# Two-layer cross-attention: the last stage's constants made during layer 1's attention, its statistics read from PSUM, and the rows of the maxima sent from SBUF to SBUF

**Profile.** The page is one execution under the profiler, slowest core; times in us unless marked ns, Lnnn a source line. Parts: engine busy times, 40 slices in busy tenths (PEclk is TensorE's granted clock), DMA queues, the critical chain, the costliest instruction groups (busy, mean ns, idle before and its releaser), DMA issues. The chain is left out here.

```text
span 1840.1 us, 39004 instructions
## 1 busy us (share of the span) xinstructions
PE 1626.7 (88%) x14676; PEld 694.6 (38%) x14676; DVE 1426.3 (78%) x1690; ACT 1268.5 (69%) x1864; POOL 246.1 (13%) x596
## 2 busy tenths in 40 slices
PE   6999479899986999289999999999999999999966
PEld 5666134444432443023333333333333333333326
DVE  3777556666634665599999999999999999999928
ACT  2333157677763774068888888888888888888870
POOL 2454301111102021300000000000000000000002
PEclk9999589999997999589999999999999999999998
DMA  5998665545511341212211212212122222221101
GB/s 159 276 279 258 165 149 109 116 106 107 116 40 61 124 134 23 55 37 41 41 40 40 42 41 41 41 41 41 42 42 41 42 42 42 42 42 41 32 24 46
DMA packets 227122, 147.27 MB, mean 80 GB/s; under 512 B 160021, under 2 KB 202133, under 8 KB 226918
## 3 DMA queue, kind: packets, MB, share of 16 engines
q1 hardware_dynamic: 219622, 127.05, 28.7%
q0 software_dynamic: 7296, 17.57, 3.2%
HBM read 103.72 MB, written 36.60 MB: 76 GB/s over the span
## 5 line engine op out<-in xcount | busy, mean ns | idle before, releaser
L1228 ACT ACTIVATE a_probs<-a_psum 128x1024 f32<-128x1024 f32 (+2 forms) x1376 | 1050.6, 806 | 228.6 <-PE a_psum L1121 119.2
L1347 DVE TENSOR_REDUCE a_m_two<-a_psum 128x1 f32<-128x1024 f32 (+1 forms) x768 | 829.8, 1108 | 125.3 <-PE a_psum L1083 117.6
L1083 PE MATMUL a_psum<-a_keys,a_queries 48*128 48x512 bf16 (+2 forms) x2560 | 476.4, 339 | 93.1 <-DVE a_m_two L1347 26.3
L1133 PE MATMUL a_psum<-a_probs,a_values 128*32 128x256 f32 (+1 forms) x8192 | 557.8, 387 | 0.1
L1121 PE MATMUL a_psum<-a_queries,a_keys 50*128 50x512 bf16 (+1 forms) x1664 | 413.9, 384 | 14.2 <-ACT a_probs L1228 3.6
L1351 DVE TENSOR_REDUCE a_m_two<-a_psum 128x2 f32<-128x1024 f32 (+1 forms) x320 | 351.4, 1115 | 43.0 <-PE a_psum L1083 43.0
L1133 PEld LDWEIGHTS a_psum<-a_probs,a_values 128*32 128x32 f32 (+1 forms) x8192 | 211.2, 109 | 257.3 <-issue 168.7
L1083 PEld LDWEIGHTS a_psum<-a_keys,a_queries 48*128 48x128 bf16 (+1 forms) x2560 | 144.5, 95 | 296.3 <-DVE a_m_two L1347 94.5
L1121 PEld LDWEIGHTS a_psum<-a_queries,a_keys 50*128 50x128 bf16 (+1 forms) x1664 | 100.8, 94 | 255.1 <-ACT a_probs L1228 178.7
L1117 PE MATMUL a_psum<-a_queries,a_keys 99*128 99x256 bf16 x768 | 127.0, 281 | 35.6 <-DMA a_queries<-mrows 23.4
L905 POOL COPY a_values<-a_values_in 128x104 f32<-128x104 f32 (+1 forms) x96 | 33.3, 347 | 866.8 <-PE a_psum L1133 829.5
(11 more groups left out here) (120 smaller groups left out, 916.6 us busy)
## 6 DMA issues: line engine op xcount, KB each, us to landing
a_keys<-kp SPq DMA_DIRECT2D x768, 26.0 KB
proj_hT<-in_ctxT SPq DMA_DIRECT2D x16, 800.5 KB, 9.2
mid_mask<-in_mask SPq DMA_DIRECT2D x16, 800.5 KB, 4.3
kp<-proj_pc_k SPq DMA_DIRECT2D x32, 288.0 KB, 4.2
a_keys<-kp SPq DMA_DIRECT2D x32, 288.0 KB
v<-proj_vals POOLq DMA_DIRECT2D x8, 768.0 KB, 4.9
a_keys<-kp SPq DMA_DIRECT2D x32, 192.0 KB
a_queries<-qp SPq DMA_DIRECT2D x32, 192.0 KB
```

The source lines that it names most:

```text
L1083: mm = nc.tensor.matmul(max_psum[:, n % 2, i, at:at + keys_n], queries[slot][r0:r1, j, qb * P:(qb + 1) * P], keys[slot][r0:r1, j % KH, k0: ...
L1133: mm = nc.tensor.matmul(out_psum[32 * j:32 * j + 32, :], values[G % 2][0:rows, fast.FIRST // P + kb, j % KH, :], probs_ring[0:rows, 2 * kb ...
L1228: nc.scalar.activation(probs_ring[0:rows, halves[0]:halves[-1] + 1, :], buf[0:rows, 0:len(halves), :], ACT.Exp).then_inc(probs_ready, 1)
L1347: ins = dve.tensor_reduce(m_two[:, G % 2, jq, at:at + 1], buf, AX.XY, ALU.max)
```

**Old kernel.**

| | us |
|---|---|
| median of 3 runs | 1848.81 (1845.68 to 1854.12) |
| the profiled execution | 1841.83 |
| its span | 1840.1 |
| layer 0's attention, about 220 to 556: PE busy, ACT busy, DVE busy | 293.61, 222.19, 207.94 |
| layer 1's attention, 780 to 1783: PE, ACT, DVE busy | 951.36, 871.36, 919.22 |
| from 1783 to the end, 58 us: PE, ACT, DVE, POOL busy | 30.54, 2.21, 40.06, 15.60 |

**Computes.**

```python
# layer 0
h = concatenate([ctx, x], axis=1)
q = (x @ q_w + q_b).reshape(b, 256, 16, 16)
k, v = split(h @ kv_w + kv_b)
attn = where(mask, einsum(q, k) / 16, -inf)
o = einsum(softmax(attn), v) @ out_w + out_b + x
o = o * rsqrt(mean(o * o) + EPS) * postnorm_w
x1 = gelu(o @ w1 + b1) @ w2 + b2 + x
# layer 1
q, k, v = x1 @ Wq + bq, ctx @ Wk + bk, ctx @ Wv + bv
attn = softmax(einsum(q, k) / sqrt(8) + mask1)
y = einsum(attn, v) @ Wo + bo + x1
out = (y - mean(y)) * rsqrt(var(y) + EPS) * gamma + beta
```

**Modification.**

- `finish`'s weights, bias, gamma and beta are loaded at the start of layer 1's attention. Its constants (`chosen`, the identity) are made on GpSimd after GpSimd's last work of that stage, and there the output bias is added to `x_T`. The first half of the sums is loaded and inverted in layer 1's last batch; the second half in `finish`, at its second pair of tiles.
- `finish` takes the statistics of a tile from PSUM. ScalarE writes the normalised tile from PSUM with scale and bias; the work goes by pairs of tiles.
- The turned maxima go from `m_turned` to the rows of the queries' tile, in 2 (layer 0) or 4 (layer 1) transfers, issued ahead of the previous group's stores.
- The middle stage makes `chosen` in four parts, and the wait for its last query stores is in layer 1's attention, after the first two loads.

```diff
-                def keep_rows(b, G):
-                    sp.wait_ge(m_read, b * NG + G + 1)
...
-                    sp.dma_start(mrows[G % 2].rearrange("c (j p) -> (c j) p", p=P), m_turned[:]).then_inc(m_kept, 16)
-
-                def load_kept(b, G):
+                def send_rows(b, G):
+
                     n = G % SLOTS
-                    sp.wait_ge(m_kept, 16 * (b * NG + G + 1))
...
+                    sp.wait_ge(m_read, b * NG + G + 1)
+                    for c in range(2):
+                        for part in range(M_LOADS // 2):
+                            r, heads = (EXTRA + 1, 4) if L0 else (64 * part + COMBOS * D, 2)
+                            j0 = c * NJ + QB * heads * part
+                            sp.dma_start(queries[n][r + c:r + c + 1, heads * part:heads * part + heads, :].rearrange("c j q -> c (j q)"),
+                                         m_turned[j0:j0 + QB * heads, :]).then_inc(m_in[n], 16)
...
                         if L0 and there(1):
-                            keep_rows(*at(1))
+                            send_rows(*at(1))
                         if G:
                             store(sp, b, G - 1)
                         elif not first:
                             store(sp, b - 1, NG - 1)
-                        if L0 and there(1):
-                            load_kept(*at(1))
...
+                        if not L0 and last and G == NG // 2:
+                            for i in range(2):
+                                sp.wait_ge(stored[i], 16 * STORES * (NG // 2) * (B // 2))
+                            following.load_den(sp, scratch, 0)
...
+                if not L0:
+                    following.prepare(pool, scratch["x_T"])
...
+                    following.invert_den(dve, 0)
...
             def _(pool):
+                selection(pool, chosen[:, 0:HALVES * CB], chosen_set, D0)
                 pool.memset(eps[:], EPS).then_inc(constants, 1)
                 pool.memset(mean_of[:], 1.0 / H).then_inc(constants, 1)
-                selection(pool, chosen, chosen_set, D0)
+                for c in range(1, NCH):
+                    selection(pool, chosen[:, HALVES * CB * c:HALVES * CB * (c + 1)], chosen_set, D0, CB * c)
...
+    def prepare(self, pool, x_T):
+        selection(pool, self.chosen, self.chosen_set, D1)
+        identity(pool, self.ident, self.ident_done)
+        pool.wait_ge(self.loaded, 16 * self.LOADS)
+        for i in range(HALVES):
+            for b in range(B):
+                pool.tensor_scalar(x_T[:, i, b], x_T[:, i, b], self.b_o[:, i:i + 1], None, ALU.add).then_inc(self.x_biased, 1)
...
+                for g in range(NT // QB):
+                    a = slice(g * QB, (g + 1) * QB)
+                    act.wait_ge(eps_added, g + 1)
                     nc.scalar.activation(std[:, a], std[:, a], ACT.Sqrt).then_inc(root, 1)
+                    act.wait_ge(shifted_by, g + 1)
+                    for T in range(g * QB, (g + 1) * QB):
+                        nc.scalar.activation(y[:, T], psum[:, 2 + T % RING, 0:H], ACT.Identity, bias=shift[:, T:T + 1],
+                                             scale=std[:, T:T + 1]).then_inc(normed, 1)
...
-                        dve.tensor_tensor(y[:, T], psum[:, 2 + T % 6, 0:H], b_o[:], ALU.add).then_inc(proj_read, 1)
-                        dve.wait_ge(proj_read, T + 1)
-                        dve.bn_stats(stats[:, T], y[:, T]).then_inc(stat_step, 1)
+                        dve.bn_stats(stats[:, T], psum[:, 2 + T % RING, 0:H]).then_inc(stat_step, 1)
...
-                        dve.tensor_scalar(y[:, T], y[:, T], mean_var[:, T, 0:1], std[:, T:T + 1], ALU.subtract, ALU.mult)\
-                           .then_inc(normed, 1)
...
+                    dve.scalar_tensor_tensor(out=shift[:, a].unsqueeze(2), in0=mean_var[:, a, 0:1], scalar=-1.0, in1=std[:, a].unsqueeze(2),
+                                             op0=ALU.mult, op1=ALU.mult).then_inc(shifted_by, 1)
```

More of the change, by code:

```diff
@@ L159, in all_stored, with late_stored @@
             self.early_stored(eng, i, B // 2)
-            self.late_stored(eng, i, B // 2)
+        self.late_stored(eng)
+    def late_stored(self, eng):
+        for i in range(2):
+            self.others_stored(eng, i, B // 2)
     def sync(self, sp, t, scratch):
@@ L548, in choose, with attention @@
         short()
-def attention(nc, t, scratch, layer, proj=None, following=None):
+def attention(nc, t, scratch, layer, producer, following):
     L0 = layer == 0
@@ L631, in attention @@
         FAST_CONSTS = 6
-        M_LOADS = 1 if L0 else 2
-        mrows = scratch[f"mrows{layer}"]
+        M_LOADS = 2 if L0 else 4
         ROW_STEPS = 2 if L0 else 4
@@ L649, in inputs_stored @@
         def inputs_stored(eng):
-            if proj:
-                for i in range(2):
-                    proj.late_stored(eng, i, B // 2)
+            producer.late_stored(eng)
         def fast_rows(eng, n):
@@ L787, in fast_program @@
                 load_values(0, 1)
[L788 to L791, removed]
+                send_rows(0, 0)
+                following.load(sp, t, scratch["x_T"])
                 def body(b, first, last):
@@ L804, in body @@
                             store(sp, b - 1, NG - 1)
-                        if L0 and there(1):
-                            load_kept(*at(1))
                         if not L0 and there(1):
-                            keep_rows(*at(1))
+                            send_rows(*at(1))
                         if there(2):
                             load_values(*at(2))
-                        if not L0 and there(1):
-                            load_kept(*at(1))
+                        if not L0 and last and G == NG // 2:
+                            for i in range(2):
+                                sp.wait_ge(stored[i], 16 * STORES * (NG // 2) * (B // 2))
+                            following.load_den(sp, scratch, 0)
                 for b in range(B):
@@ L817, in general_program @@
             def general_program():
+                inputs_stored(sp)
+                following.load(sp, t, scratch["x_T"])
                 if L0:
-                    inputs_stored(sp)
-                    following.load(sp, t, scratch["x_T"])
                     rest.sync(sp, t, scratch)
@@ L954, in fast_program @@
                     body(b, b == 0, b == B - 1)
+                if not L0:
+                    following.prepare(pool, scratch["x_T"])
             def general_program():
+                inputs_stored(pool)
                 if L0:
-                    inputs_stored(pool)
                     rest.all_stored(pool)
                 program(general)
+                if not L0:
+                    following.prepare(pool, scratch["x_T"])
             choose(pool, flag, general_program, fast_program)
@@ L1398, in identity, with selection, __init__ @@
                        pattern=[[-1, P]], channel_multiplier=1).then_inc(sem, 1)
-def selection(pool, tile, sem, D):
+def selection(pool, tile, sem, D, first=0):
     heads, D_half = H // D, P // D
-    blocks = P // heads
     c = tile[:].rearrange("p (r i) n -> p r i n", i=HALVES)
+    blocks = c.shape[1]
+    start, made = D * heads * first, 3 * (first // blocks)
     pattern = [[D * heads, blocks], [D * D_half, HALVES], [1, P]]
     pool.memset(tile[:], 1.0).then_inc(sem, 1)
[L1410 to L1413, removed]
+    pool.wait_ge(sem, made + 1)
+    pool.affine_select(out=c, in_=c, compare_op=ALU.is_ge, fill=0.0, base=start, pattern=pattern, channel_multiplier=-D).then_inc(sem, 1)
+    pool.wait_ge(sem, made + 2)
+    pool.affine_select(out=c, in_=c, compare_op=ALU.is_ge, fill=0.0, base=D - 1 - start,
                        pattern=[[-step, n] for step, n in pattern], channel_multiplier=D).then_inc(sem, 1)
 class MiddleInputs:
-    def __init__(self, nc, ctx):
+    def __init__(self, nc, sems, ctx):
         sb = lambda name, shape: ctx.enter_context(nc.sbuf_tensor("mid_" + name, shape, F32))
@@ L1425, in __init__, with queries_stored, late_stored @@
         self.b_o, self.b_2, self.w_n, self.b_q = [sb(name, [P, HALVES]) for name in ("b_o", "b_2", "w_n", "b_q")]
-        self.loaded = ctx.enter_context(nc.semaphore("mid_loaded"))
+        self.loaded = sems.enter_context(nc.semaphore("mid_loaded"))
         self.LOADS = 9 + HALVES
+        self.q_stored = [sems.enter_context(nc.semaphore(f"mid_q_stored{i}")) for i in range(2)]
+        self.q_stored_pool = [sems.enter_context(nc.semaphore(f"mid_q_stored_pool{i}")) for i in range(2)]
+    def queries_stored(self, eng, i, chunks):
+        stores = G1 // 2 * CB
+        eng.wait_ge(self.q_stored[i], 16 * stores * chunks)
+        eng.wait_ge(self.q_stored_pool[i], 16 * stores * chunks)
+    def late_stored(self, eng):
+        for i in range(2):
+            self.queries_stored(eng, i, NCH // 2)
     def load(self, sp, t, xT):
@@ L1479, in middle @@
         b_qs = sb("b_qs", [P, HALVES], F32)
```

(133 more changed lines are left out.)

65 lines of the change are left out of this document (14 added, 51 removed).

**Effect.** The edit saved 2.3% of the run time.

The changed kernel takes 1806.82 us, the median of 4 runs (1805.97 to 1807.59), beside 1848.43 us before (4 runs, 1845.68 to 1854.12): a ratio of 0.9773, with a 95% interval of 0.9752 to 0.9794.

The account below looks back on a forecast made before the run. It took TensorE's wait for rows in layer 0, the last stage's idle start and VectorE, and the middle stage's late first matmul as limits; 16 + 10 + 2 + 1.5, about 30 us off 1848.8, gave 1820 us, 8 in 10 between 1808 and 1836.

Parts of the forecast that it names:

- I count 16 us: Layer 0's attention: of TensorE's 24.7 us wait for the maxima's rows, 16 us becomes time gained.
- some of the freed time would be waited for again at ScalarE: Layer 0's attention: TensorE also waits 77.5 us for ScalarE, so not all the freed row wait is gained.
- The listed wait: Layer 0's attention: TensorE's 24.7 us in 21 waits for the maxima's rows from DRAM, which should vanish.
- one hop and the place ahead of the stores: Layer 0's rows: one hop, ahead of five stores, takes a whole transfer and those stores' issue out of the path.
- The last stage: Final stage: spreading matmuls start about 6 us earlier and 4 us more come behind, 10 us in all.
- The series behind: Last stage from its first tile: VectorE, the limit, loses work to ScalarE but gets half the reciprocal; 4 us gained.
- The middle stage: Between the layers: first matmul starts when a quarter of the 0/1 tile and the sums' reciprocal are ready; 2 us.
- The moved wait for the query stores: Store wait moved behind the first loads: gives 1 to 2 us, summed as 1.5.
- Layer 1: Layer 1's attention: it has no such wait for rows, and gains nothing from the direct rows.
- The feared delay of the keys: Layer 1: small transfers delay SyncE's key loads 0.5 us in each of 64 groups, leaving about 1851 us.

**Why the prediction was too cautious.**

**The main cause was named, its size was not.** The predicted gain rested first on layer 0's attention, where TensorE waited 24.7 us for the rows of the maxima, which its second score matmul reads: sending them directly from SBUF to SBUF and ahead of the stores was to remove the wait, and 16 us of it were to be gained. This stretch became 22.6 us shorter, the largest part of the 35.7 us by which the traces differ. With the way through DRAM put back in the old order, and all the rest of the change kept, the gain was gone: 1827.9 us against 1806.8, and layer 0's stretch 335.5 us long against 312.4.

**The step that failed is "I count 16 us", and its ground, that some of the freed time would be waited for again at ScalarE.** The term measured 22.6 us. TensorE's wait for ScalarE was not a second limit that would take time back. It was in part the echo of the late rows: late scores left ScalarE idle, and its late exponentials then held TensorE. With the rows' own wait, TensorE's wait for ScalarE fell from 77.5 to 46.6 us and ScalarE's for the scores from 100.8 to 74.5; with the old way of the rows put back they were 80.1 and 100.8.

**The listed wait was the wrong measure, in both directions.** It was to vanish, but of the 24.7 us 11.1 lay in the first two of the 32 groups (8 batches of 4), and 10.2 stayed there. The groups behind listed 13.6 us and gave nearly all of the 22.6. The measure that works is the distance, in each group, from the copy of the turned maxima on ScalarE to TensorE's first scores that need them. Where it is 5.21 us the period of the groups is 9.13 us, and it lengthens by each microsecond above that: 0.97 late gave 0.98 more before, 0.63 gave 0.63 with the old way put back, 1.79 gave 1.79 with the rows sent directly but behind the stores. Groups 3 to 31 were all late before, by at least 0.2 us, while only 17 waits were listed for them, 12.1 us in total; their lateness sums to 18.4 us, which is what they gave.

**Late rows cost more where TensorE's clock fell behind them.** The other 4.0 us came from the last group: 1.7 from its later rows, and the rest while TensorE, after a wait of 1.50 us for the rows, had a granted clock of 0.50 (1.2 GHz) from 537.86 to 544.50 us, where the changed kernel had 1.00. The prediction had no term for this. A wait is not always followed by such a fall: with the rows sent directly but behind the stores one of 1.63 us was not, and what decides it was not tried.

**That one hop and the place ahead of the stores both matter was right, and it is more than a sum.** Sent directly but behind the five stores, the rows kept the kernel at 1831.2 us; through DRAM but ahead of the stores it took 1856.4 us, slower than before the change. The first puts 3.1 us of store issues on the way of the rows. The second makes SyncE wait for the landing of the DRAM write, 93.7 us in 31 waits, before it can issue anything else. Of the two ways only the direct one went first without such a wait of SyncE.

The Trainium skill, in "DMA: Bandwidth & Descriptors", section "Anatomy of one DMA — SWDGE (gpsimd) path", says that DMA engines do not wait on semaphores, and that any such wait is made by the issuing sequencer ahead of dispatch. The trace agrees for SyncE, with those 93.7 us on its queue.

**The last stage was forecast at 10 us and gave 12.7.** Its start was right: 6 us were forecast, and the first statistics came 6.3 us sooner. The series behind was forecast at 4 us and gave 6.3: VectorE, busy 33.9 of 39 us before, fell to 24.3 of 32, so that TensorE's matmuls make up most of the chain that ended last. With the constants made late and the new series kept, the stage took 49.3 us, between 57.4 before and 44.7 after: the constants are worth 4.6 us and the series 8.1.

**The middle stage was forecast at 3 to 4 us and gave none;** its stretch became 1.4 us longer. The first matmul did come 2.2 us sooner. Then the output projection took 5.73 us for 3.67, because it now began while the granted clock was 0.50, and the first matmul result of the MLP was copied out only 0.7 us sooner. In another execution of the same code for this stage the granted clock was 1.00 over the whole projection, which took 3.67 us, and the copy came 2.9 us sooner than before. Of these 2.9 only 1.0 was left at layer 1's first maximum (208.3 us after the stage's entry, for 209.3 before), so the clock is not all that kept the gain small; what took the rest is not shown. The moved wait for the query stores gave nothing: from VectorE's last operation of the stage to layer 1's first maximum it takes 22.7 us where it took 22.0.

**Layer 1 neither gained nor lost**, as forecast: 1018.4 us and 1018.7. There the rows go directly, but still behind the previous group's stores: it is layer 0's alone that go ahead of them. The feared delay of the keys by its four small transfers a group did not come.

**The range was too tight from below, and part of the miss is chance.** The measured time lies 13.2 us under the predicted one. The terms explain about half: they gave 35.7 us in the traces where 28.8 were taken off. Their errors partly cancelled: layer 0 gave 6.6 us more than forecast and the last stage 2.7 more, the middle stage 4.9 less; 1.9 came from stretches with no term, 1.6 of them by chance ahead of layer 0, and 0.7 from rounding 29.5 to 28.8. The other 6.3 us come about because the one traced execution of before was a short one, 6.6 us under the median; in which stretch the longer executions spend this is not shown. In 12 later runs the median of before was 1844.56 us, 37.7 above the changed kernel's.

**What to carry to other kernels.**

Where a loop passes a result over a queue that also issues stores, measure the distance from producer to consumer in each round and compare the rounds: the waits that a profile lists can miss lateness that every round pays, and can hold waits that the change does not touch. A round trip that is replaced by a direct transfer and moved forward in its queue is one change, not two: moved forward alone, it can block the queue that it was to relieve. And a wait for a second engine is only a second limit if it stays when the first wait goes.

**What was not expected of the hardware.**

The way through DRAM had no fixed price. With the 4 KB write and the load that waited for it both issued ahead of the stores, and nothing between the two, it took 1.36 us from the issue of the one to that of the other in the first group and 3.3 in the median of all groups. In the three of the first 31 groups in which no keys had been issued in the 4 us ahead of the write it took 1.33 to 1.36 us, in the 28 others 2.4 to 6.0. That points to the keys' transfers, but the last group took 3.2 us without them, and no run of its own tried it.

The spread between executions went with the rows. The kernels whose period is 9.13 us throughout spread by 1.6 and 1.9 us over 4 runs each. The three with late rows spread by 6.2, 10.6 and 11.6 over 5 or 6 runs, and the kernel before by 9.6 over 12.

At the head of the middle stage the same code met TensorE's clock at either level: in four of five executions with the change the projection began at 0.50 and took 5.73 to 6.13 us, in one it was at 1.00 throughout and took 3.67, and the first result of the MLP was copied out 2.2 to 2.7 us sooner. What decides the level there was not tried.
